# Writing out the first four half slots of a pipelined attention and expert kernel, with two batches in flight

**Trace summary.** The page is one execution under the profiler, slowest core; times in us unless marked ns, Lnnn a source line. Parts: engine busy times, 40 slices in busy tenths (PEclk is TensorE's granted clock), DMA queues, the critical chain, the costliest instruction groups (busy, mean ns, idle before and its releaser), DMA issues.

```text
span 434.1 us, 8293 instructions
## 1 busy us (share of the span) xinstructions
PE 285.0 (66%) x2641; PEld 215.8 (50%) x2641; DVE 326.3 (75%) x1452; ACT 179.8 (41%) x392; POOL 277.3 (64%) x314
## 2 busy tenths in 40 slices
PE   1876657678566678677967696779577754641461
PEld 0555435456455556555745475557555543541350
DVE  1771540668588988988899889988998889999830
ACT  1121125223525473537354735563546254642330
POOL 4574074448765876686668867885786778864400
PEclk9999967578558869885789698958886986665676
DMA  6210000000000000010001010001000110000111
GB/s 118 54 30 20 0 2 1 0 2 1 2 0 2 12 2 15 6 20 1 11 9 18 0 18 3 15 0 18 6 12 0 19 19 0 14 9 18 19 20 24
DMA packets 25360, 5.86 MB, mean 14 GB/s; under 512 B 19444, under 2 KB 24821, under 8 KB 25334
## 3 DMA queue, kind: packets, MB, share of 16 engines
q1 hardware_dynamic: 23988, 4.10, 5.4%
q0 software_dynamic: 512, 1.05, 1.0%
q10 hardware_dynamic: 834, 0.40, 0.4%
HBM read 3.44 MB, written 2.10 MB: 13 GB/s over the span
## 4 chain that ended last, share of the span: by engine, by line
DVE 34%; PE 29%; ACT 13%; POOL 11%; issue 10%; DMA 2%; DVEq 0%; POOLq 0%; ACTq 0%
DVE best L618 4%; PE pQ L1021 3%; ACT ohl L1110 3%; DVE key L784 3%; PE pB L959 3%; DVE win L650 2%; PE pS L1027 2%; PE pB L881 2%; DVE win L657 2%; PE pM L1034 2%; POOL q L392 2%; POOL q_rs L370 2%; PE pT L975 2%; ACT L1210 2%; ACT L1208 2%
## 5 line engine op out<-in xcount | busy, mean ns | idle before, releaser
L975 PE MATMUL pT<-ohl,ohw 128*32 128x64 f32 x1024 | 49.6, 374 | 38.4 <-ACT ohl L1110 38.4
L975 PEld LDWEIGHTS pT<-ohl,ohw 128*32 128x32 f32 x1024 | 44.4, 178 | 42.7 <-issue 29.1
L387 POOL TENSOR_TENSOR keym<-key,keylt 128x1024 f32<-128x1024 f32 x16 | 37.6, 2351 | 36.5 <-DVE keylt L627 36.5
L374 POOL TENSOR_TENSOR q_rn<-q_ss,mhalf_c 128x16 f32<-128x16 f32 x16 | 46.9, 2934 | 9.5 <-DVE q_ss L678 9.5
L1110 ACT ACTIVATE ohl<-ohlb 128x1024 f32<-128x1024 bf16 x32 | 32.0, 1046 | 33.5 <-DVE ohlb L730 33.5
L392 POOL TENSOR_TENSOR q<-q_r,b_sb 128x512 f32<-128x512 f32 x16 | 23.3, 1458 | 27.4 <-DVE q_r L745 27.4
L370 POOL TENSOR_TENSOR q_rs<-q_ss,mhalf_c 128x8 f32<-128x8 f32 x16 | 29.1, 1821 | 13.5 <-DVE q_ss L672 13.5
L623 DVE MAX8 best<-keym 128x8 f32<-128x64 f32 x256 | 35.4, 210 | 2.4 <-POOL keym L387 2.4
L1065 PE MATMUL pS<-kb,q_nT 64*128 64x128 f32 x256 | 28.2, 385 | 10.9 <-DVE q_r L745 8.0
L618 DVE MAX8 best<-key 128x8 f32<-128x64 f32 x256 | 33.9, 209 | 0.0
L356 POOL TENSOR_TENSOR cand<-rel 128x128 int32<-128x128 int32 (+4 forms) x80 | 32.4, 438 | 1.3
(11 more groups left out here) (190 smaller groups left out, 759.3 us busy)
## 6 DMA issues: line engine op xcount, KB each, us to landing
scratch<-sct SPq DMA_DIRECT2D x64, 16.0 KB, 1.9
wacc<-scratch SPq DMA_DIRECT2D x16, 64.0 KB, 1.8
out_dram<-res SPq DMA_DIRECT2D x16, 64.0 KB, 1.6
wqT_sb<-ffn_wqT_dram ACTq DMA_DIRECT2D x1, 256.0 KB
wx_sb<-wx_dram SPq DMA_DIRECT2D x1, 256.0 KB
h_all<-tok_dram,ids_sb POOLq DMA_INDIRECT x16, 2.6
wout_sb<-woutT_dram SPq DMA_DIRECT2D x1, 256.0 KB
wfxT_sb<-wfxT_dram SPq DMA_DIRECT2D x1, 256.0 KB
```

What stands on the lines that cost most here:

```text
L374: G.tensor_tensor(q_rn[:, :], q_ss2[:, :], mhalf_c[:, :], ALU.pow).then_inc(F["rn"], 1)
L387: G.tensor_tensor(keym[:, :, :], key[:, :, :], keylt[:, :, :], ALU.mult).then_inc(S["mask"], 1)
L975: last = T.matmul(pT[32 * j:32 * j + 32, c * GRP * LO:(c + 1) * GRP * LO], ohw[:, :, first:P:P // GRP], ohl[:, :, first:P:P // GRP].rearra ...
```

**Starting point.**

| | before |
|---|---|
| time, median of 3 | 434.75 us (434.71 to 436.69) |
| the profiled execution: its time, its span | 435.97 us, 434.1 us |
| busy: VectorE (DVE), TensorE (PE), GpSimd (POOL), ScalarE (ACT) | 75%, 66%, 64%, 41% |
| the chain that ended last: DVE, PE, ACT, POOL, issue | 34%, 29%, 13%, 11%, 10% |
| granted TensorE clock, mean over the run | 0.786 |

**Computes.**

```python
h = take(tok_weight, x)                                   # 2048 tokens x 128
# attention over 32 slices in each of 8 heads, for each row of 256 tokens
x_mid = (norm(h) @ Wx.T + bx)                             # 8 heads x 64
fx_mid = (norm(h) @ Wfx.T + bfx)
slice_weights = softmax((x_mid @ Wslice.T + bslice) / temperature)
slice_token = (fx_mid^T @ slice_weights) / (slice_weights.sum(tokens) + 1e-05)
q, k, v = slice_token @ Wq.T, slice_token @ Wk.T, slice_token @ Wv.T
out_slice = softmax(q @ k^T * scale) @ v
h = h + (slice_weights @ out_slice) @ Wout.T + bout
# product-key expert layer, token by token
q = layernorm(norm(h) @ Wq.T + bq) * ln_g + ln_b          # 8 heads x 64
s0, s1 = l2norm(q0) @ l2norm(keys0).T, l2norm(q1) @ l2norm(keys1).T   # 64 scores each
top 16 of s0, top 16 of s1, top 16 of their 256 sums -> index fi = ix0 + ix1, w = softmax(fs)
out = sum(gelu(norm(h) . expert_down[fi]) * w * expert_up[fi])
h = h + out
```

**Change tried.** The slots -1 and 0 are taken out of the slot loops and written out operation by operation, in an order of their own on each engine; the code of a slot is split into functions for it. The second batch's normalisation, logits (in the upper half of `pS`), softmax and slice weights stand beside the first batch's attention, and its slice sums and the rest beside the query chains of tiles 0 and 1. The statistics of the gathered tokens are taken in four groups instead of three, with a semaphore of its own for the last eight gathers. The gates of tiles 0 and 1 are the last operation of ScalarE there. Cut to its core:

```diff
+            def shifted(t0):
+                gp.wait_ge(F["qr"], t0 + 1)
+                G.tensor_tensor(q_1[:, :, :], q_r[:, :, :], b_sb[:, :].unsqueeze(1).broadcast_to([P, H, DH]),
+                                ALU.add).then_inc(F["q1"], 1)
+
+            def slice_weights(b):
+                gp.wait_ge(A["rsum"], b + 1)
+                G.tensor_tensor(a_sw[:, :, :].rearrange("p t (h m) -> p (t h) m", m=M), a_e[:, :, :],
+                                a_rsum[:, :].unsqueeze(2).broadcast_to([P, TPB * H, M]),
+                                ALU.mult).then_inc(A["sw"], 1)
+
+            def token_deviation(b):
+                gp.wait_ge(F["mv"], b + 1)
+                G.tensor_tensor(l_rs[:, :], l_mv[:, :, 1], eps_c[:, 0:TPB], ALU.add).then_inc(F["t"], 1)
+                gp.wait_ge(F["t"], b + 1)
+                G.tensor_tensor(l_rs[:, :], l_rs[:, :], mhalf_c[:, 0:TPB], ALU.pow).then_inc(F["rs"], 1)
...
+            att_deviation(2, slice(TPB, 2 * TPB))
             gp.wait_ge(setup_v, 1)
             G.tensor_tensor(k_rn[:, :], k_ss[:, :], mhalf_c[0:PK, 0:2], ALU.pow).then_inc(setup_p, 1)
-            for i in range(FIRST, LOOP0):
+            slice_weights(0)
+            for t in range(TILES // 2, TILES):
+                gather(t, gathered2)
+            G.iota(idx_iota[:, :], [[1, PK]], 0, 0)
+            G.iota(lo_iota[:, :, :], [[1, LO], [0, P]], 0, 0,
+                   allow_small_or_imprecise_dtypes=True).then_inc(pc, 1)
+            att_deviation(3, slice(2 * TPB, TILES // 2))
+            slice_weights(1)
+            token_deviation(0)
+
+            deviation(0)
+            shifted(0)
+            unit_halves(0)
+            deviation(1)
+            shifted(1)
+            unit_halves(1)
+            token_deviation(1)
+            att_deviation(4, slice(TILES // 2, TILES))
+
+            for i in range(1, LOOP0):
                 for k in range(2):
                     slot(i, k, stages(i, k))
-                    if i == 0 and k == 0:
-                        att_deviation(3, slice(2 * TPB, TILES))
-                    if i == FIRST and k == 0:
-                        for t in range(TILES // 2, TILES):
-                            gather(t, gathered)
-                        G.iota(idx_iota[:, :], [[1, PK]], 0, 0)
-                        G.iota(lo_iota[:, :, :], [[1, LO], [0, P]], 0, 0,
-                               allow_small_or_imprecise_dtypes=True).then_inc(pc, 1)
-                        att_deviation(2, slice(TPB, 2 * TPB))
...
             def att_norm(b):
-                dv.wait_ge(A["rs"], min(b, 2) + 1 if isinstance(b, int) else 3)
+                dv.wait_ge(A["rs"], (1, 2, 3, 3)[b] if isinstance(b, int) and b < 4 else 4)
...
+            att_stats(2, range(TPB, 2 * TPB), gathered1, 16 * TPB)
             query_means()
 
-            lg = pB[:, :].rearrange("p (g m) -> p g m", m=M)
-
-            def att_max(b):
+            def logits_in(bank):
+                return bank.rearrange("p (g m) -> p g m", m=M)
+
+            def att_max(b, bank=pB[:, :]):
                 dv.wait_ge(A["lg"], b + 1)
-                V.tensor_reduce(a_mx[:, :], lg, AX, ALU.max).then_inc(A["mx"], 1)
-
-            def att_sub(b):
+                V.tensor_reduce(a_mx[:, :], logits_in(bank), AX, ALU.max).then_inc(A["mx"], 1)
+
+            def att_sub(b, bank=pB[:, :]):
                 dv.wait_ge(A["mx"], b + 1)
-                V.tensor_tensor(a_e[:, :, :], lg, a_mx[:, :].unsqueeze(2).broadcast_to([P, TPB * H, M]),
+                V.tensor_tensor(a_e[:, :, :], logits_in(bank), a_mx[:, :].unsqueeze(2).broadcast_to([P, TPB * H, M]),
                                 ALU.subtract).then_inc(A["sub"], 1)
...
+            def query_scaled(t0):
+                dv.wait_ge(F["rq"], t0 + 1)
+                dv.wait_ge(F["q"], t0 + 1)
+                V.tensor_tensor(q_r[:, :, :], pS[:, 0:INNER].rearrange("p (h d) -> p h d", d=DH),
+                                q_rs[:, :].unsqueeze(2).broadcast_to([P, H, DH]), ALU.mult).then_inc(F["qr"], 1)
+
+            def keys_of(kk, t1):
+                dv.wait_ge(F["y"], t1 + 1)
+                V.scalar_tensor_tensor(key[:, :, :].bitcast(I32), y[kk][:, :].rearrange("p (l e) -> p l e", e=PK),
+                                       IDX, idx_iota[:, :].unsqueeze(1).broadcast_to([P, HS, PK]),
+                                       ALU.logical_shift_left, ALU.bitwise_or).then_inc(S["key"], 1)
...
+            att_max(0)
+            att_sub(0)
+            query_weight()
+            att_sum(0)
+            att_rsum(0)
+            query_rest()
+            att_norms(0)
+            att_token(0)
+            att_norm(1)
+            V.tensor_tensor(bqg, bqc, g_sb[0:1, :].unsqueeze(1).broadcast_to([1, H, DH]),
+                            ALU.mult).then_inc(setup_t, 1)
+            split(10, 0, BLG)
+            att_stats(3, range(2 * TPB, TILES // 2), gathered, 16 * (TILES // 2 - 2 * TPB))
+
+            ahead = pS[:, 512:1024]
+            att_smax(0)
+            att_ssum(0)
+            att_probs(0)
+            att_max(1, ahead)
+            att_sub(1, ahead)
+            att_sum(1)
+            att_rsum(1)
+            att_residual(0)
+            query_stats(0)
+            next_tokens(-1, 1)
+            next_tokens(0, 0)
+
+            att_norms(1)
+            att_token(1)
+            query_squares(0)
+            query_scaled(0)
+            half_squares(0)
+            att_smax(1)
+            query_squares(1)
+            att_ssum(1)
+            att_probs(1)
+            query_scaled(1)
+            att_stats(4, range(TILES // 2, TILES), gathered2, 16 * (TILES // 2))
+            half_squares(1)
+            keys_of(0, 0)
+            att_residual(1)
+            query_stats(1)
+            next_tokens(0, 1)
+            next_tokens(1, 0)
+
+            for i in range(1, LOOP0):
                 for k in range(2):
                     slot(i, k, stages(i, k))
-                    if i == FIRST and k == 0:
-                        V.tensor_tensor(bqg, bqc, g_sb[0:1, :].unsqueeze(1).broadcast_to([1, H, DH]),
-                                        ALU.mult).then_inc(setup_t, 1)
-                        split(10, 0, BLG)
-                        att_stats(2, range(TPB, 2 * TPB), gathered1, 16 * TPB)
...
-            def att_xT(b):
+            def att_xT(b, bank=pA):
                 pe.wait_ge(A["x"], b + 1)
                 for k in range(TPB):
-                    last = T.transpose(pA[:, k * P:(k + 1) * P], a_x[:, k, 0:D], ident[:, :])
+                    last = T.transpose(bank[:, k * P:(k + 1) * P], a_x[:, k, 0:D], ident[:, :])
                 last.then_inc(A["xTp"], 1)
 
-            def att_logits(b):
+            def att_logits(b, bank=pB[:, :]):
                 pe.wait_ge(A["xT"], b + 1)
                 if isinstance(b, int) and b == 0:
                     pe.wait_ge(logit_weight, 1)
                     pe.wait_ge(row_parts, 1)
                 for k in range(TPB):
-                    o = pB[:, k * HM:(k + 1) * HM]
+                    o = bank[:, k * HM:(k + 1) * HM]
                     T.matmul(o, a_xT[:, k, :], lw[:, :], start=True, stop=False)
                     last = row_bias(o, BLG, HM)
...
+            def token_transpose(k, t0):
+                pe.wait_ge(F["x2"], t0 + 1)
+                pe.wait_ge(F["ss"], t0)
+                T.transpose(pM[:, 0:P], x2[k][:, :], ident[:, :]).then_inc(F["x2Tp"], 1)
+
+            def query_transposed(k, t0):
+                pe.wait_ge(F["x2T"], t0 + 1)
+                for c in range(4):
+                    last = T.matmul(pQ[:, c * P:(c + 1) * P], wqc[:, 2 * c:2 * c + 2, :].rearrange("p h d -> p (h d)"),
+                                    x2T[k][:, :], start=True, stop=True)
+                last.then_inc(F["qc"], 1)
+
+            def query(k, t0):
+                T.matmul(pS[:, 0:INNER], x2T[k][:, :], wqg[:, :, :], start=True, stop=False)
+                row_bias(pS[:, 0:INNER], BQG, INNER).then_inc(F["q"], 1)
+                T.matmul(pM[:, P + k * P:2 * P + k * P], x2T[k][:, :], downT_sb[:, :],
+                         start=True, stop=True).then_inc(F["inner"], 1)
+
+            def query_sums(t0):
+                pe.wait_ge(F["sq"], t0 + 1)
+                pe.wait_ge(F["ss"], t0)
+                for c in range(4):
+                    last = T.matmul(pM[:, 384 + 2 * c:386 + 2 * c], q_sq[:, c, :], half_c[:, :], start=True, stop=True)
+                last.then_inc(F["ssp"], 1)
+
+            def unit_transpose(t1):
+                pe.wait_ge(F["qn"], t1 + 1)
+                for c in range(4):
+                    last = T.transpose(pQ[:, c * P:(c + 1) * P],
+                                       q_n[:, 4 * c:4 * c + 4, :].rearrange("p l d -> p (l d)"), ident[:, :])
+                last.then_inc(F["qnTp"], 1)
+
+            def scores(t1):
+                pe.wait_ge(F["qnT"], t1 + 1)
+                for c in range(4):
+                    for n in range(2):
```

(169 more changed lines are left out.)

4 lines of the change are left out of this document (removed).

**Effect.** Run time went down by 2.9%.

The changed kernel takes 423.91 us (median of 4; 422.86 to 428.06) beside 435.72 us of the kernel before (median of 4), ratio 0.971 with a 95% interval of 0.964 to 0.979. The same kernel, run again beside other runs of the kernel before, gave 425.96 against 437.81 us, ratio 0.976 (0.970 to 0.981). The gain is 11.8 and 11.9 us of medians, 2.4% to 2.9%. The prediction was 427.2 us in a range of 424.0 to 430.5: the direction was right, the gain of 7.5 us too small.

A forecast was written before the change was run, and what follows sets the result against it. Bound by latency, not by any engine: -12.8 (slice products) + 4.4 (tile 0's query) + 4.0 (GpSimd) - 3.1 (gates) = -7.5 us from 434.75, so 427.2 us, 8 times in 10 between 424.0 and 430.5.

The forecast's parts named there:

- The bound: Where the change acts, latency binds and no engine; one chain leads to the normalised tokens of tiles 2 and 3.
- The start of the slice products: Second batch's slice products, slot 0: start at 47.6 us, 12.8 us earlier than 60.37, waiting only for tile 0's token transpose.
- The 0.6 us for the logits: Second batch's logits, now standing ahead of the first batch's mix, add 0.6 us before the slice products.
- Tile 0's query, given back: TensorE does tile 0's query products between slice products and slice-token transposes: 4.4 us given back.
- GpSimd's line: GpSimd does tile 1's inverse root and unit halves ahead of the deviation tiles 2 and 3 need: 4.0 us given back.
- The gates: Gates, two table loads and small activations go behind everything else on ScalarE: about 3.1 us off the chain from 69.20.
- The lead: The slots behind slot 0 are unchanged, so the lead of 7.5 us is expected to last to the end.
- The way to the other side: DVE and GpSimd wait in line, denser TensorE start lowers later clock: 5 us lost to each, 437.3 us; slower 0.04.

**Why the prediction was right in its direction and too small in its gain.**

**The main cause.** The second batch's softmax was put into the gaps of the first batch's attention, and its slice products (TensorE's eight matmuls of the normalised tokens by the slice weights) with their norms were put ahead of tile 0's query. With these two steps, and without the late gates and the new order of tile 1's query, the kernel took 427.61 us beside 437.81 of the kernel before; the whole change took 425.96 beside the same 437.81. So 10.2 of the 11.9 us come from them, and the other 1.7 us can't be told from nothing (ratios 0.973 to 0.980 and 0.970 to 0.981). Neither step does it alone. With the softmax early and the old order behind it the gain was 2.7 us (433.68 against 436.40). There VectorE takes its work in order: the slice products were done at 55.8 us, their norms came at 59.35, behind tile 0's half squares, and TensorE was idle for 3.6 us. That is a part of the loss; the rest of it was not taken apart. With the new order behind a late softmax the gain was 3.0 us (433.43 against 436.40), since the slice weights weren't there before 60 us.

**The bound, right.** The prediction said that a chain of latencies bounds this stretch and no engine does. In the same stretch of work TensorE was idle for 22.7 us before and 14.5 us after, 8.1 of the 11.0 us by which the normalised tokens of tiles 2 and 3, where the next slot starts, came earlier.

**The start of the slice products, right in mechanism, 2.0 us too little.** Predicted 47.6 us, 12.8 earlier than before; the profile has 45.57, 14.8 us earlier. The 0.6 us for the logits ahead of the first batch's mix were about right: where eight small TensorE products ahead of them took 1.79 us, the first batch's tokens came at 46.63 us with these logits and at 46.09 without; where these products took 0.99 to 1.10 us, at 44.69 and 44.28. The rest is how long TensorE's products took: these eight 0.99 instead of 1.79 us, and the first two of the stage behind them 0.69 instead of 1.19. As far as the runs show that is luck, and no effect of the change: three kernels with the same order up to there had the long ones. In one of these, with the early softmax, the slices first and the gates not moved, the slice products started at 47.5 us, as predicted. The four profiles with the early softmax and the slices first have 45.50, 45.57, 45.94 and 47.51 us.

**Tile 0's query, given back: right.** Predicted 4.4 us; measured 48.15 to 52.59 us, 4.4. In a second profile of the changed kernel, with faster products, it was 3.2.

**GpSimd's line, the step that failed: 4.0 us predicted, 1.2 measured.** The prediction added the whole inverse root and unit halves of tile 1 (2.91 + 1.05) to the attention's path, because they stand ahead of the next deviation (the first step from the token statistics to the normalised tokens) in GpSimd's order. But they ran beside the last products of the second batch's attention. Its token statistics were ready at 71.43 us and GpSimd began the deviation at 72.66; in the second profile the wait was 1.2 us too. With the gates not moved it was nothing, as in the kernel before, where the same two operations already stood ahead of the same deviation and were done 1.06 us before it could start. A queue costs what it still has to do when the other input is ready, not what stands in it.

**The gates, about right alone, nearly nothing here.** Predicted 3.1 us. In the kernel before, moved alone, they gave 2.7 us of time (interval 1.4 to 4.9). On top of the early softmax and the slices first they gave 0.9 us, which can't be told from nothing. Without the gates on the path GpSimd's line through both tiles' queries was the later one: the statistics came 1.7 us earlier in the stage, and 0.6 us of that went into the wait for GpSimd. So the prediction counted a saving that another line took back, which hid part of the error in GpSimd's term.

**The sum.** Predicted: -12.8 + 4.4 + 4.0 - 3.1 = -7.5 us. In the profile the slice products came 14.8 us earlier, and from them to the tokens took 73.67 - 45.57 = 28.1 us instead of 84.70 - 60.37 = 24.3, so -14.8 + 3.8 = -11.0 us; the prediction had +5.3 for the second part. So 2.0 us of the miss are the lucky start and 1.5 us the terms behind it. With the gates not moved the second part was 75.56 - 47.51 = 28.05 us, +3.7: tile 0's query (4.2 us there) covers all of it, and GpSimd's cost and the gates' saving, +0.9 together in the prediction, do not show. The lead lasted to the end about as predicted: 11.0 us at the tokens and 12.4 us of the span in one profile, 13.4 and 12.5 in the other. The 2.4 us by which the second had its tokens earlier than the first were gone at the end (spans 421.6 and 421.7 us).

**The way to the other side didn't come.** VectorE's key, statistics and half squares ahead of the second residual cost little: TensorE was done at 70.04 and the residual began at 70.20, right behind the key. In the changed kernel with only the second batch's softmax put back to its late place TensorE was done at 78.48 and the residual began at 79.15, so there the key held it for 0.6 us. The mean granted clock of the profiled run was 0.771 and 0.763 after the change and 0.786 before, but the kernel before had 0.743 to 0.793 in 25 runs, so no fall is shown, and none cost the lead.

**The noise was underrated.** The kernel before took 433.6 to 439.1 us in 25 runs; the 434.75 us on which the forecast stood lies low in that. The range of 424.0 to 430.5 us missed the median of 423.91 by 0.1 us, and the second measurement, 425.96, lies inside it. The side of that bound is chance; the gain, 11.8 and 11.9 us instead of 7.5, is not.

**What to carry to other kernels.**

When work is moved ahead to fill gaps, look on every engine that it passes through for what stands in front of its next step: an in-order engine that takes up the result late gives a part of the lead back, and here the two moves gave about 3 us each by themselves and 10 to 12 together. Charge an operation that stands ahead in a queue only with what is left of it when the other input arrives, look first whether it already stood there before the change, and don't add the savings of two chains that run side by side: the slower one sets the end.

**What the runs showed of the hardware.**

TensorE was fast and slow at moments that differ for the same work. Eight small products that start at about 27 us took 0.99 and 1.08 us in the two profiles of the changed kernel and 1.79 us in three kernels with the same order on every engine up to the first batch's end. In one profile of the changed kernel tile 0's transposed query took 1.71 us (L1048), in the other:

```profile
47.98 0.89 PE pQ L1048 x8
48.88 0.86 PE pS L1053 x2
```

Their stages were 29.0 and 26.6 us, so two profiles of one kernel differ by 2.4 us in this stretch alone, and yet both executions took the same time (423.50 and 423.43 us): what one profile gains in a stretch need not be there at the end.

The record of the granted clock isn't to be trusted alone. Where the eight products were short it read 1.00 from 28 to 30 us and 0.50 from 32 to 34; where they were long it read 1.00 from 26 to 40 us. The kernel with the early softmax and the slices first and the changed kernel, 34 to 36 us (busy of PE, PEld, DVE, ACT, POOL, then granted clock, DMA):

```profile
34.00:36.00 2.00, 1.44 (x15) 0.93 (x18) 0.00 (x0) 0.38 (x1) 1.99 (x3) 1.00 0.29 74
```

```profile
34.00:36.00 2.00, 1.24 (x33) 0.73 (x25) 0.00 (x0) 0.55 (x2) 1.99 (x3) 0.50 0.26 66
```

The first reads 1.00 (2.4 GHz) and the second 0.50 (1.2 GHz), but the sixteen products of the slice tokens' values (L990) took 1.05 us in both, which is their slow duration: in the changed kernel with the softmax put back to its late place the same group took 0.57 us at 68.57, at a record of 1.00. The Trainium skill, TensorE: Matmul & The Clock Gate, section "Seeing it yourself", says of the records of the clock gate (HAM) "Don't fully trust per-event HAM data"; these traces agree: 1.05 us at a record of 1.00 and of 0.50.

A change of ScalarE's table cost the load and nothing else that shows: 1.28 us, with the next activation 0.01 us behind it (load at 69.05, gates at 70.34). The Trainium skill, ScalarE: Activation LUTs, section "What ACT_TABLE_LOAD costs", has about 1.28 us for the load, which the trace confirms, and as much again for a drain, about 2.66 us for a switch; here two switches with two activations took 69.05 to 72.23, 3.2 us, so the measurement decides for the load alone.
